# First attention: masked exponentials cleared by GpSimd, without causal products in the score pass

## The edit

In the score pass of the first attention the causal products are gone. GpSimd instead sets the forbidden exponentials of each unit's diagonal block to zero, with one `affine_select` per unit after ScalarE's exponential, placed between the steps of the term split of another element. The weighted products wait for the clears instead of the exponentials, and the first two of them stand one step later in TensorE's order. VectorE's and ScalarE's orders are adapted. A further part, which only lets the later windowed attention reuse semaphores, is left out here.

```diff
@@ VectorE, one iteration
+                            if live(b):
+                                maximum(b, 4)
                             if live(c):
                                 sums(c, 0)
                             if live(b):
-                                maximum(b, 4)
+                                maximum(b, 5)
                             if live(c):
                                 scaled(c, 0)
                                 sums(c, 1)
-                            if live(b):
-                                maximum(b, 5)
-                            if live(c):
                                 scaled(c, 1)
                             if live(b):
                                 maxima_split(b)
@@ ScalarE, one iteration
-                                for n in range(4):
+                                for n in range(5):
                                     exponentials(c, n)
                                 inverse_sums(c, 0)
-                                exponentials(c, 4)
+                                exponentials(c, 5)
                                 inverse_sums(c, 1)
-                                exponentials(c, 5)
@@ TensorE, scores
-                                                    qst[0:STACK, h0 + m, q0:S], start=True, stop=(kind == 1))
-                            if kind == 0:
-                                last = nc.tensor.matmul(buf[:, m * nq:m * nq + P], identb[:, :],
-                                                        W["causal"][:, 1, :], start=False, stop=True)
+                                                    qst[0:STACK, h0 + m, q0:S], start=True, stop=True)
@@ TensorE, weighted
-                        pe.wait_ge(exp_done.sem, exp_done.at(j, exps_for[g]))
+                        if kind:
+                            pe.wait_ge(exp_done.sem, exp_done.at(j, exps_for[g]))
+                        else:
+                            pe.wait_ge(cleared.sem, cleared.at(j, exps_for[g]))
@@ TensorE, one iteration: weighted(c, 0) from before scores(c, 3) to before scores(c, 4),
@@ weighted(c, 1) from before scores(c, 4) to before scores(c, 5)
-                            pe.wait_ge(v_ready.sem, v_ready.at(c, 1))
-                            weighted(c, 0)
...
-                            if c:
-                                pe.wait_ge(added.sem, added.at(c - 1, 1))
-                            weighted(c, 1)
+                            pe.wait_ge(v_ready.sem, v_ready.at(c, 1))
+                            weighted(c, 0)
...
+                            if c:
+                                pe.wait_ge(added.sem, added.at(c - 1, 1))
+                            weighted(c, 1)
@@ GpSimd
+                    def clear(j, n):
+                        kb, h0, nh, q0 = score_unit(n)
+                        tile = prob[:, kb, h0:h0 + nh, q0:q0 + P]
+                        pool.wait_ge(exp_done.sem, exp_done.at(j, n + 1))
+                        nc.gpsimd.affine_select(tile, tile, pattern=[[0, nh], [1, P]], compare_op=ALU.is_ge, fill=zero,
+                                                base=0, channel_multiplier=-1).then_inc(cleared.sem, 1)
+
+                    def parts0(i):
+                        j, c = i + 2, i
+                        ch = Chain(pool, split_step.sem, 1, split_step.at(j, 0))
+                        if live(j):
+                            pool.wait_ge(norm_ready.sem, norm_ready.at(j, 1))
+                            ch.link(nc.gpsimd.tensor_tensor(whole(qk), whole(qk), whole(qkn), ALU.mult))
+                            if j:
+                                pool.wait_ge(*stacked(j - 1))
+                            ch.link(nc.gpsimd.tensor_copy(whole(part[0]), whole(qk)))
+                        if live(c):
+                            clear(c, 0)
+                            clear(c, 1)
+                        if live(j):
+                            ch.link(nc.gpsimd.tensor_tensor(whole(res), whole(qk), whole(part[0]), ALU.subtract))
+                        if live(c):
+                            clear(c, 2)
+                        if live(j):
+                            ch.link(nc.gpsimd.tensor_copy(whole(part[1]), whole(res)))
+                        if live(c):
+                            clear(c, 3)
+                            clear(c, 4)
+                        if live(j):
+                            nc.gpsimd.tensor_tensor(whole(part[2]), whole(res), whole(part[1]),
+                                                    ALU.subtract).then_inc(split_step.sem, 1)
+                        if live(c):
+                            clear(c, 5)
@@ GpSimd, one iteration
-                        if kind == 0 and 3 <= i + 7 < B:
-                            gather(i + 7)
-                        if live(i + 2):
+                        if kind == 0:
+                            parts0(i)
+                            if 3 <= i + 7 < B:
+                                gather(i + 7)
+                        elif live(i + 2):
                             parts(i + 2)
```

More of the change, by code:

```diff
@@ L358, in build @@
         first_signals = {}
+        second_signals = {}
         first_stacks = []
@@ L402, in signal @@
                     before = first_signals[name]
-                    return Signal(before.sem, per, before.at(B, 0))
+                    second_signals[name] = Signal(before.sem, per, before.at(B, 0))
+                    return second_signals[name]
                 first_signals[name] = Signal(sem(f"{pre}_{name}"), per)
@@ L443, in attention0 @@
                 sim_sum, sim_norm, sim_dot, sim_done = (signal(n, 1) for n in ("sim_sum", "sim_norm", "sim_dot", "sim_done"))
+                cleared = signal("cleared", units)
                 ln_step_s, ln_log_s, sim_log = signal("ln_step_s", TT), signal("ln_log_s", 1), signal("sim_log", 1)
@@ L1312, in parts @@
                     def parts(j):
                         ch = Chain(pool, split_step.sem, 1, split_step.at(j, 0))
[L1314 to L1318, removed]
+                        pool.wait_ge(qk_read.sem, qk_read.at(j, 2))
@@ L1332, in _ @@
                     if kind == 0:
+                        zero = nc.gpsimd.to_reg(0.0)
                         for j in range(3):
@@ L1395, in attention1 @@
             nmax, nb, nT, sel, band = W["nmax1"], W["nb1"], W["nT1"], W["sel"], W["band"]
+            again = ("q_mm", "k_mm", "v_mm", "v_ready", "max_mm", "max_done", "nmax_split", "nmaxT", "score_mm", "exp_done",
+                     "pv_mm", "rec_ready", "head_out", "proj_mm", "added", "max_step", "nmaxT_ready")
             def signal(name, per):
+                if name in again:
+                    before = second_signals[name]
+                    return Signal(before.sem, per, before.at(B, 0))
                 return Signal(sem(f"w_{name}"), per)
```

## The computation

```python
qn = _l2norm(q); kn = _l2norm(k)                      # 16 heads of 16 dimensions
scores = jnp.einsum('bhqd,bhkd->bhqk', qn, kn) * qkscale
causal = jnp.tril(jnp.ones((s, s), bool))
scores = jnp.where(causal, scores, jnp.finfo(scores.dtype).min)
attn = jax.nn.softmax(scores, axis=-1)
o = jnp.einsum('bhqk,bhkd->bhqd', attn, v)
```

## Baseline

| | us |
|---|---|
| median of 3 runs (2282.68 to 2287.71) | 2287.36 |
| profiled execution, its own time | 2286.46 |
| profiled execution, span | 2284.7 |
| 150 to 450 us of the span (first attention): TensorE busy | 300.00 of 300 |
| the same stretch, VectorE / ScalarE / GpSimd busy | 201.9 / 192.4 / 110.8 |
| the same stretch, granted TensorE clock | 1.00 |
| start of GpSimd's first operation for one element, and for the next | 258.06 and 285.10 |
| GpSimd clear in the later attention, 128x512 / 128x768 | 0.635 / 0.848 each |

### Its profile

One profiled execution on the slowest core, in us unless ns is written; L12 is line 12 of the kernel. 1 busy time (PEld: TensorE's weight loads), 2 busy tenths in 40 slices (PEclk: granted clock), 3 DMA queues, 4 the chain that ended last, 5 costly groups with the idle time before them and its releaser, 6 DMA issues. The chain is left out here.

```text
span 2284.7 us, 43390 instructions
## 1 busy us (share of the span) xinstructions
PE 2005.7 (88%) x17527; PEld 1440.8 (63%) x17527; DVE 1154.4 (51%) x2449; ACT 862.7 (38%) x1711; POOL 636.2 (28%) x610
## 2 busy tenths in 40 slices
PE   2799999985799999759999999999999977399991
PEld 1578888864566666446777777777777756255551
DVE  5466666641667767433232233322323237677776
ACT  1366666641355555413233333333233222032330
POOL 2433333301323233002222222222222220155551
PEclk9899999987899999879999999999999995599995
DMA  3755555512856657020000000000000015022226
GB/s 81 97 73 79 76 71 72 73 27 45 103 72 87 81 77 79 6 86 1 1 1 2 1 2 1 2 1 2 2 1 1 2 38 207 14 70 77 79 77 235
DMA packets 128830, 120.01 MB, mean 53 GB/s; under 512 B 14249, under 2 KB 119225, under 8 KB 128377
## 3 DMA queue, kind: packets, MB, share of 16 engines
q1 hardware_dynamic: 120281, 94.42, 24.8%
q0 software_dynamic: 8352, 22.82, 3.8%
HBM read 43.57 MB, written 21.89 MB: 29 GB/s over the span
## 5 line engine op out<-in xcount | busy, mean ns | idle before, releaser
L1678 POOL TENSOR_SCALAR_AFFINE_SELECT prob<-prob 128x768 f32<-128x768 f32 (+1 forms) x128 | 94.9, 742 | 647.9 <-ACT prob L1608 647.9
L1712 PE MATMUL psC<-hT,w 128*128 128x256 f32 x1024 | 256.2, 395 | 0.8 <-ACT hT L1590 0.8
L1712 PEld LDWEIGHTS psC<-hT,w 128*128 128x128 f32 x1024 | 186.8, 192 | 42.6 <-issue 21.7
L1496 DVE TENSOR_TENSOR kT<-psC,bk 128x512 f32<-128x512 f32 x64 | 44.3, 692 | 227.1 <-PE psC L1712 227.1
L775 ACT ACTIVATE prob<-psC 128x1024 f32<-128x1024 f32 x128 | 130.5, 1020 | 55.9 <-PE psC L1042 50.9
L2278 PE MATMUL psA<-w_up,xT 128*128 x284 | 140.0, 616 | 1.4 <-ACT xT L2321 1.4
L549 DVE TENSOR_REDUCE nmax<-psA 128x4 f32<-128x1024 f32 (+1 forms) x96 | 116.8, 1217 | 32.7 <-PE psA L1011 19.6
L549 DVE TENSOR_REDUCE nmax<-psB 128x4 f32<-128x1024 f32 x96 | 116.9, 1217 | 27.0 <-PE psB L1008 17.4
L1321 POOL CAST part<-qk 128x1024 bf16<-128x1024 f32 x32 | 33.2, 1036 | 334.7 <-ACT qk L749 318.7
L1750 PE MATMUL psC<-w,hT 128*128 128x512 f32 x256 | 122.7, 612 | 0.0
L1838 PE MATMUL psC<-wo,ot 128*128 128x256 f32 x512 | 114.8, 382 | 1.4 <-DVE ot L1524 1.4
(11 more groups left out here) (326 smaller groups left out, 4607.4 us busy)
## 6 DMA issues: line engine op xcount, KB each, us to landing
qst<-part SPq DMA_DIRECT2D x192, 128.0 KB
kst<-part SPq DMA_DIRECT2D x192, 128.0 KB
yk<-y_rows SPq DMA_DIRECT2D x16, 512.0 KB, 6.8
hT_all<-hT SPq DMA_DIRECT2D x16, 256.0 KB, 2.5
hT<-hT_all SPq DMA_DIRECT2D x16, 256.0 KB, 3.2
w_up<-in_mlp_w SPq DMA_DIRECT2D x8, 512.0 KB, 7.3
flat_rows<-z SPq DMA_DIRECT2D x8, 512.0 KB, 4.0
out_h<-hres SPq DMA_DIRECT2D x8, 512.0 KB, 5.1
```

Of the source, the lines that this page charges most:

```text
L1678: nc.gpsimd.affine_select(tile, tile, pattern=[[0, 4], [1, nq]], compare_op=ALU.is_ge, fill=zero, base=0, channel_multiplier=-1).then_inc( ...
L1712: last = nc.tensor.matmul(bank[which][:, x * S:(x + 1) * S], w[:, which, d, c * P:(c + 1) * P], hT[:, d, at:at + S], start=(d == 0), stop= ...
```

## On the chip

New time over old: 1.0076, so slower.

The changed kernel took 2302.02 us (median of 4, 2301.31 to 2308.24), the kernel before 2286.77 us beside it: a ratio of 1.0076, 95% interval 1.0055 to 1.0098. It is slower by about 15 us.

The account below looks back on a forecast made before the run. The prediction took VectorE's in-order chain to the second layer norm, with TensorE's transposes waiting, as the bound: net +1.2 us for about 13 to 14 of 16 elements, +16 us, so 2302 us, 0.6% slower; range 2282 to 2313.

Parts of the forecast that it names:

- The path it named: First attention: VectorE, in order, runs scaling, maxima split, second layer norm late; TensorE's transposes, without slack, wait for the normalisation.
- 1.2 us per element for 13 to 14 elements: First attention, net loss claimed: +1.2 us for about 13 to 14 of the 16 elements, +16 us.
- Only 0.3 us of the removed 1.9: Score phase: 32 causal products, 1.9 us of TensorE per element, go, but the phase ends only 0.3 us earlier.
- that point moves by at most 0.2 us: Score phase: VectorE's third maximum ends and scores reusing its buffer start; claimed to move by at most 0.2 us.
- The sixth exponential, put ahead of the inverse sums: ScalarE: exponential at about 270.9 before the second group's inverse sums; VectorE's scaling starts at about 272.9, before at 271.64.
- Split, statistics and normalisation were to slide by 1.2 to 1.3 us: VectorE after the scaling: maxima split, second layer norm's statistics and normalisation all 1.2 to 1.3 us later; TensorE's transposes wait.
- The rest of the element was to follow back to back: TensorE after the second layer norm's transposes: the element's remaining work was claimed to follow without gaps.
- GpSimd has time enough for the clears: GpSimd, idle for half of each element: six clears add about 4.7 us and come before the weighted products needing them.
- GpSimd's last subtraction 6 us later: GpSimd's term split: its last term comes some 6 us later, claimed still in time for the next element.

## Afterwards

### Why the prediction was right, and where its reasons were not

The prediction was 2302 us, and 2302.0 us were measured. The path it named is the one that decided: VectorE's in-order chain from the second head group's scaling over the split of the maxima to the second layer norm, and TensorE's transposes at its end. But it reckoned with 1.2 us per element for 13 to 14 elements; measured were 1.74 us per element in the steady part and 15.9 us in all. That errors of both signs cancelled to a fraction of a microsecond is luck.

**The main cause, shown.** The changed kernel is slower because VectorE reaches the second layer norm late, for two reasons that each undo a gain. With the causal products of the score pass simply left out of the old kernel, the time was 2261.0 us, 25 us faster. The new orders of VectorE, ScalarE and TensorE together took 23 of them: the changed kernel without its clears took 2284.1 us. The clears, by pushing GpSimd's work into VectorE's split of the maxima, took 18 more, to 2302.0. Each reason was undone by one edit. With the last GpSimd subtraction held until after the split the kernel took 2286.1 us. With the split and the statistics then also put ahead of the second group's scaling on VectorE it took 2266.2 us, with every clear in place.

**Only 0.3 us of the removed 1.9 was to survive in the score phase: wrong.** That phase, from an element's first row maximum to the start of the projections on TensorE, became 1.24 us shorter. The step that failed was "that point moves by at most 0.2 us", said of the third maximum, which I took to be bound by VectorE's work ahead of it. It moved by 1.08 us. One piece of the work ahead, a small product, took 1.02 us while GpSimd's cast ran, and 0.18 us once it no longer met a GpSimd operation. With the products left out of the old kernel and nothing else changed, an element became 1.36 us shorter, and the small product fell from 0.95 to 0.26 us on average. How much of the 1.36 us is owed to it stays open.

**The sixth exponential, put ahead of the inverse sums, was to make the scaling 1.2 us late: late it is, but not for that.** From the first maximum on, the scaling started 0.1 us later than before, not 1.3, since the score phase had gained so much. But against the old orders without the products it was 1.4 us late. ScalarE's order is at most 0.3 us of this: put back alone it gave 2305.7 us, and with the subtraction moved as well 2287.7 us. In the old orders the sixth maximum stood between the second group's sums and their scaling on VectorE and filled the time in which ScalarE inverts the sums. Now the maximum comes first, and VectorE idles for 1.23 us between sums and scaling, with the split behind it. Taking the split out from behind that wait gave 20 us. The weighted products that the sums are taken from also start 1.5 us later after the first maximum than in the old orders without the causal products (7.36 against 5.90), as they stand one step later on TensorE. No run put that order back alone, so its share in the delay is not shown.

**Split, statistics and normalisation were to slide by 1.2 to 1.3 us and the transposes to wait: right in size, for another reason.** The normalisation came 1.13 us later from the first maximum on, and the transposes 1.01. The split makes up 1.02 us of the 1.13: its first two steps took 0.82 and 0.56 us in place of 0.17 and 0.19 while GpSimd ran. I had moved GpSimd's last subtraction 6 us later in my reckoning and asked only whether it is in time for the next element; I had not asked what VectorE does then.

**The rest of the element was to follow back to back, and I put nothing for a slower clock: wrong.** In 4 of 11 elements, after TensorE's waits of 0.73 and 1.45 us, the granted clock averaged 0.57 over the next 4 us, and these elements lasted 29.4 us in place of 28.0 to 28.3. That is an estimated 0.76 us of the 1.74 us that an element lost. GpSimd's first operation of the 16th element came 18.7 us later than before (465.28 against 446.61), and the drained end of the pipeline gave back about 3, for 15.9 at the end of the first attention, where I had multiplied 1.2 us by 13 to 14 elements.

**GpSimd has time enough for the clears: right.** With the clears kept out of the split the element takes 27.15 us, and without the clears 27.13.

### What to carry to other kernels

When work moves to an engine that is idle half of the time, look at what it pushes into which moment of the others: GpSimd had the time, but its shifted subtraction and a clear fell on four tiny VectorE steps on the critical path and stretched them from 0.8 to 1.8 us. On an engine that runs in order, an operation that waits for a round trip (sums, inverse on another engine, scaling) belongs behind the work that others wait for; moving the others ahead of one such operation was worth 20 us here. And measure a removal alone, in the old order, before reordering around it: it was worth 25 us, which the reordering hid.

### What was not expected of the hardware

A 128x32 operation on VectorE took up to 1.1 us in place of 0.17 when it met a GpSimd operation that had started first; its end lay 0.03 to 0.05 us behind GpSimd's. Maxima read from PSUM kept their 1.22 us beside the same GpSimd work.

The clock fell after waits of 0.73 and 1.45 us, with about 1.1 us of products between them, in some elements and not in others that look alike, and the three variants with one wait of 1.2 to 1.6 us at the same place kept 1.00 in all their steady elements (150 to 450 us). What tells the two apart stays open.
